# Attention scores as full-height products in an attention-plus-experts layer on eight cores

### What is the reference?

```python
xn = layernorm(x)                                  # x: (4, 512, 256)
# attention: 16 query heads of 16, one key head and one value head
qkv = xn @ w_attn                                  # q 256, k 16, v 16 columns
q, k = rotary(q), rotary(k)
attn = softmax(q @ k.T * 16 ** -0.5)
a = (attn @ v).transpose(0, 2, 1, 3).reshape(B, T, E) @ w_out
# 32 experts of width 96; top 8 of softmax(xn @ gate_kernel), normalised to sum 1
f = sum over chosen e of weight_e * ((silu(xn @ gate_e) * (xn @ up_e)) @ down_e)
return x + a + f
```

### What was edited?

- S and sT: the key stack is transposed into `kz`, two copies of 128 rows, one with the lower 64 rows zero and one with the upper 64 zero. Each product contracts over all 128 rows, where it contracted over 64; a unit of the ring has two products of 512 columns. The ring has two slots of two banks (three of one bank before), and the `pv` bank is gone into it.
- Maxima: VectorE writes them into the token-major query stack `qa`, which TensorE transposes a second time (`Tm`); the transposes of the maxima (`T2`) and their DMAs are gone.
- Chunks go in pairs through tanh, products, weighting and halves; RAWS 5 to 6, SLOTS 9 to 8.
- The identity is made by GpSimd and not loaded. The routing weights are transposed once (`wq`) and spread by VectorE's `stream_shuffle`, eight times; the way through HBM is gone.
- The input's own two blocks come in one DMA; the cos/sin table is issued earlier; the lists of steps are written out instead of planned, in another order.

```diff
-SLOTS = 9
-RAWS = 5
-RINGS = 3
-HBUF = 4
-WARM = 20
+SLOTS = 8
+RAWS = 6
+RINGS = 2
+GBUF, HBUF = 3, 3
+WARM = 18
...
-        kT = sb("kT", [P, T], F32R)
-        qT = sb("qT", [P, QSLOTS, 2, TOK], F32R)
+        kz = sb("kz", [P, 2, T], F32R)
+        qT, qTm = sb("qT", [P, 2, 2, TOK], F32R), sb("qTm", [P, 2, 2, TOK], F32R)
...
-        ring = [psum(f"ring{i}") for i in range(RINGS)]
+        ring = [psum(f"ring{i}", 2) for i in range(RINGS)]
...
-                elif name == "ident":
-                    sp.dma_start(identf[:], ident).then_inc(ident_in, 16)
...
-                elif name == "maxima":
-
-                    q = at[0]
-                    wait_emptied(sp, ("T2", q))
-                    for pair in range(2):
-                        sp.dma_start(qT[M_AT:M_AT + HS + 1:HS, q % QSLOTS, pair, :].bitcast(F32),
-                                     nmaxT[2 * pair:2 * pair + 2, q % 2, :].bitcast(F32)).then_inc(maxima_in, 16)
...
+            nc.gpsimd.affine_select(identf[:], ones, pattern=[[-1, P]], compare_op=ALU.is_equal, fill=0.0, base=0,
+                                    channel_multiplier=1).then_inc(fixed, 1)
...
+                    nc.scalar.activation(kz[0:HS, 0, :], slot(("kT",))[0:HS, 0:T], ACT.Copy).then_inc(khi_done, 1)
+                    nc.scalar.activation(kz[HS:P, 1, :], slot(("kT",))[HS:P, 0:T], ACT.Copy).then_inc(ring_by_act, 1)
...
+                elif name == "shuffle":
+                    g = at[0]
+                    wait_emptied(dve, ("wq",))
+                    nc.vector.stream_shuffle(wb[:, g, :], wT[:], mask=[g] * VW).then_inc(shuffle_done, 1)
...
-                    largest = nmax[:, q % 2, n // 2 % 2, n // 4, n % 2:n % 2 + 1].bitcast(F32R)
-                    nc.vector.tensor_reduce(largest, bank(("S", q, n))[:], AX.X, ALU.max, negate=True).then_inc(ring_by_dve, 1)
+                    head, b = QH * q + n // 2 * 2, n % 2
+                    scores = slot(("S", q, n))[:].rearrange("p (m t) -> p m t", m=2)
+                    nc.vector.tensor_reduce(qa[:, b, head:head + 2, M_AT].bitcast(F32R), scores, AX.X, ALU.max, negate=True
+                                            ).then_inc(ring_by_dve, 1)
...
-                    pair, b, rows = n // 4, n // 2 % 2, slice(n % 2 * HS, (n % 2 + 1) * HS)
-                    pe.matmul(dst[:], qT[rows, q % QSLOTS, pair, b * P:(b + 1) * P], kT[rows, :], start=True, stop=True
-                              ).then_inc(ring_full, 1)
+                    pair, b = n // 2, n % 2
+                    for m in range(2):
+                        mm = pe.matmul(dst[:, m * T:(m + 1) * T], qT[:, q % 2, pair, b * P:(b + 1) * P], kz[:, m, :], start=True,
+                                       stop=True)
+                    mm.then_inc(ring_full, 1)
...
-                    pair, rows = n % QH // 2, slice(n % 2 * HS, (n % 2 + 1) * HS)
-                    for j in range(2):
-                        kb = n // QH * 2 + j
-                        mm = pe.matmul(dst[:, j * TOK:(j + 1) * TOK], kT[rows, kb * P:(kb + 1) * P], qT[rows, q % QSLOTS, pair, :],
-                                       start=True, stop=True)
+                    wait_emptied(pe, ("Tm", q))
+                    for i in range(2):
+                        kb = n % 2 * 2 + i
+                        mm = pe.matmul(dst[:, i * T:(i + 1) * T], kz[:, n // 2, kb * P:(kb + 1) * P], flat(qTm[:, q % 2]), start=True,
+                                       stop=True)
                     mm.then_inc(ring_full, 1)
```

More of the change, by code:

```diff
@@ L38 @@
 NCH = NG * GR
+NPAIR = NCH // 2
 PIECE = DC * GR * P
@@ L41 @@
 PIECES = 3 * NG
-SLOTS = 9
-POOL_PIECES = (1, 2, 5, 6, 8, 9, 10, 11, 12, 15, 18, 19, 20, 23)
-DVE_CHUNKS = (6, 7, 9, 14, 16, 17, 18, 20, 23)
-RAWS = 5
+SLOTS = 8
+RAWS = 6
+RINGS = 2
 FBANKS = 3
-RINGS = 3
-HBUF = 4
-WARM = 20
+GBUF, HBUF = 3, 3
+WARM = 18
 QPARTS = (slice(0, QH), slice(QH, H))
[L53 to L61, removed]
+FIXED = 8
 SCALE = HD ** -0.5
 EPS = 1e-5
[L68 to L72, removed]
[6 rows of a table removed]
[L79 to L97, removed]
-}
@@ L101, in plan @@
[L101 to L157, removed]
@@ L168, in ring_units @@
+EMPTIED = {("act", "take"): lambda at: at, ("act", "x_other"): lambda at: ("xT_other",), ("act", "exp"): lambda at: ("sT", *at),
+           ("act", "pvs"): lambda at: ("PV", *at), ("dve", "max"): lambda at: ("S", *at), ("dve", "o_tok"): lambda at: ("turn", *at),
+           ("dve", "o_lo"): lambda at: ("oT", *at)}
 def ring_units():
-    emptied = {}
-    for engine in ("act", "dve"):
+    emptied, n = {}, {"act": 0, "dve": 0}
+    for engine in n:
         for name, *at in STEPS[engine]:
-            if (engine, name) in KINDS and "proj" not in at:
-                emptied[KINDS[engine, name](tuple(at))] = engine, 1 + sum(of == engine for of, _ in emptied.values())
+            if name == "x_lo" and at[0] == OB - 1:
+                unit = ("xT", 0)
+            elif (engine, name) == ("act", "take") and at[0] == "proj":
+                emptied["proj", 0] = "proj", OB
+                continue
+            elif (engine, name) in EMPTIED:
+                unit = EMPTIED[engine, name](tuple(at))
+            else:
+                continue
+            n[engine] += 1
+            emptied[unit] = engine, n[engine]
@@ L175, in ring_units, with counts @@
     order = [step for step in STEPS["pe"] if step in emptied]
-    return {step: (n, *emptied[step]) for n, step in enumerate(order)}, order
+    return {step: (i, *emptied[step]) for i, step in enumerate(order)}, order
 UNITS, UNIT_AT = ring_units()
-def counts(name):
-    return {at[0]: 1 + sum(n == name for n, *_ in STEPS[engine][:place]) for engine in ("dve", "pool")
+def counts(name, engines=("dve", "pool")):
+    return {at[0] if at else 0: 1 + sum(n == name for n, *_ in STEPS[engine][:place]) for engine in engines
@@ L185, in counts @@
             for place, (n, *at) in enumerate(STEPS[engine]) if n == name}
-LO_COUNT, HID_COUNT, HLO_COUNT = counts("lo"), counts("hid"), counts("h_lo")
-def program(nc, x, w_proj, w_out, experts, cos_sin, ident, spread, out):
+HI_COUNT, LO_COUNT, HID_COUNT, HLO_COUNT = counts("hi", ("act",)), counts("lo"), counts("hid"), counts("h_lo")
+SHUFFLE_COUNT = counts("shuffle")
+POOL_PIECES = {at[0] for name, *at in STEPS["pool"] if name == "lo"}
+POOL_HID = {at[0] for name, *at in STEPS["pool"] if name == "hid"}
@@ L192, in program @@
+POOL_HLO = {at[0] for name, *at in STEPS["pool"] if name == "h_lo"}
+INTO_ACC = [step for step in STEPS["pe"] if step[0] in ("down", "out")]
+def program(nc, x, w_proj, w_out, experts, cos_sin, out):
     with ExitStack() as ctx:
@@ L219, in program @@
+        qT, qTm = sb("qT", [P, 2, 2, TOK], F32R), sb("qTm", [P, 2, 2, TOK], F32R)
         v1 = sb("v1", [P, KB, VW])
-        probs = sb("probs", [P, 2, QH, KB, TOK])
-        pvs = sb("pvs", [P, 2, TOK])
-        orec, o_tok = sb("orec", [P, 2, OB, QH]), sb("o_tok", [P, OB, D])
+        probs = sb("probs", [P, 2, 2, KB, 2, TOK])
+        x_other, ones = probs[:, 1, 0, 0], probs[:, 0, 0, 0, 0, 0:P]
+        pvs = sb("pvs", [P, QUADS, TOK])
+        orec, o_tok = sb("orec", [P, 2, 2 * OB * QH]), sb("o_tok", [P, OB, D])
@@ L230, in program @@
+        nsum, nrec, sel, wgt = sb("nsum", [P, OB]), sb("nrec", [P, OB]), sb("sel", [P, OB, E]), sb("wgt", [P, OB, P])
+        wT, wb = sb("wT", [P, TOK]), sb("wb", [P, NG, TOK])
         raw = sb("raw", [P, RAWS, PIECE])
         e_hi, e_lo = sb("e_hi", [P, SLOTS, PIECE], F32R), sb("e_lo", [P, SLOTS, PIECE], F32R)
-        th, sg, hid = (sb(n, [P, 2, TOK]) for n in ("th", "sg", "hid"))
-        gu = sb("gu", [P, HBUF, TOK])
-        h_hi, h_lo = sb("h_hi", [P, HBUF, TOK], F32R), sb("h_lo", [P, HBUF, TOK], F32R)
@@ L242, in program @@
-        other_in, w_in, wo_in, ident_in, cs_in, out_done = sems("other_in w_in wo_in ident_in cs_in out_done")
-        own_in = sems(" ".join(f"own_in{b}" for b in range(OB)))
-        raw_in = sems(" ".join(f"raw_in{i}" for i in range(RAWS)))
-        fixed, bn_done, mv_done, veps_done, rstd_done, xn_done, xhi_done = sems(
-            "fixed bn_done mv_done veps_done rstd_done xn_done xhi_done")
-        proj_full, proj_taken, wT_out, maxima_in = sems("proj_full proj_taken wT_out maxima_in")
@@ L254, in program @@
-        lmax_done, lsub_done, ex_done, top8_done, rest_done, nsum_done, nrec_done, selneg_done, wgt_done, wide_done = sems(
-            "lmax_done lsub_done ex_done top8_done rest_done nsum_done nrec_done selneg_done wgt_done wide_done")
+        acc = psum("acc")
+        zero_done, own_in, other_in, w_in, wo_in, cs_in, out_done = sems("zero_done own_in other_in w_in wo_in cs_in out_done")
+        raw_in = sems(" ".join(f"raw_in{i}" for i in range(RAWS)))
+        fixed, bn_done, mv_done, veps_done, rstd_done, xn_done, xT_full, xhi_done = sems(
+            "fixed bn_done mv_done veps_done rstd_done xn_done xT_full xhi_done")
@@ L277, in emptied, with wait_emptied, f_bank @@
```

(218 more changed lines are left out.)

335 lines of the change are left out of this document (165 added, 170 removed), and 17 rows, old and new, of tables (START, STEPS).

### What does the profiler show before the change?

One profiled execution on the slowest core, in us unless ns is written; L12 is line 12 of the kernel. 1 busy time (PEld: TensorE's weight loads), 2 busy tenths in 40 slices (PEclk: granted clock), 3 DMA queues, 4 the chain that ended last, 5 costly groups with the idle time before them and its releaser, 6 DMA issues.

```text
span 129.0 us, 2828 instructions; the slowest of 8 cores (124.6 to 129.0 us)
## 1 busy us (share of the span) xinstructions
PE 113.6 (88%) x760; PEld 90.3 (70%) x760; DVE 77.8 (60%) x163; ACT 66.3 (51%) x135; POOL 57.8 (45%) x66
## 2 busy tenths in 40 slices
PE   5729983999946995999999999999999999999980
PEld 5627883987834784976676876776768788787980
DVE  0458889888924486456887355748255563581741
ACT  0066583588322345547573954574757739572320
POOL 3128692299049819935224066420772301082510
PEclk9975698599995599689999999999999999999997
DMA  2799483125665851600064000383003000000002
GB/s 70 154 335 261 176 239 88 47 51 92 179 138 160 172 192 55 241 4 0 1 238 133 0 0 8 105 260 90 34 8 119 4 0 0 5 0 3 0 5 84
DMA packets 5098, 12.09 MB, mean 94 GB/s; under 512 B 559, under 2 KB 1371, under 8 KB 5083
## 3 DMA queue, kind: packets, MB, share of 16 engines
q1 hardware_dynamic: 5083, 11.91, 32.1%
HBM read 11.60 MB, written 0.29 MB: 92 GB/s over the span
## 4 chain that ended last, share of the span: by engine, by line
PE 64%; DMA 20%; SPq 4%; issue 4%; POOL 3%; DVE 1%; ACT 1%; DVEq 0%; POOLq 0%; ACTq 0%
PE ffn L694 24%; PE acc L674 13%; PE ring L802 10%; DMA cs<-cos_sin 7%; PE pv L815 6%; DMA wb<-spread 6%; PE ring L790 5%; DMA qT<-nmaxT 5%; DMA spread<-wT 2%; PE ring L772 2%; SPq L363 1%; POOL e_lo L422 1%; PE ring L780 1%; POOL q_sin L309 1%; PE ring L823 1%
## 5 line engine op out<-in xcount | busy, mean ns | idle before, releaser
L622 DVE TENSOR_REDUCE nmax<-ring 128x1 fp32r<-128x512 f32 x32 | 21.6, 688 | 17.7 <-PE ring L790 9.4
L422 POOL TENSOR_TENSOR e_lo<-raw,e_hi 128x768 fp32r<-128x768 f32 x14 | 26.0, 1862 | 12.9 <-ACT e_hi L444 12.8
L499 ACT ACTIVATE probs<-ring 128x512 f32<-128x512 f32 x32 | 19.1, 597 | 17.4 <-PE ring L802 17.3
L331 POOL TENSOR_TENSOR hid<-gu,wb 128x256 f32<-128x256 f32 x15 | 10.9, 731 | 36.0 <-DVE gu L652 14.7
L694 PE MATMUL ffn<-x_hi,e_hi 128*128 128x256 f32 x96 | 24.2, 335 | 0.0
L694 PE MATMUL ffn<-x_hi,e_lo 128*128 128x256 f32 x96 | 20.4, 296 | 2.7 <-POOL e_lo L422 2.7
L444 ACT ACTIVATE e_hi<-raw 128x768 fp32r<-128x768 f32 x24 | 19.9, 838 | 0.9 <-DMA raw<-experts 0.7
L694 PE MATMUL ffn<-x_lo,e_hi 128*128 128x256 f32 x96 | 20.1, 292 | 0.0
L694 PEld LDWEIGHTS ffn<-x_hi,e_hi 128*128 128x128 f32 x96 | 15.3, 200 | 6.5 <-issue 4.4
L694 PEld LDWEIGHTS ffn<-x_hi,e_lo 128*128 128x128 f32 x96 | 15.8, 202 | 2.9 <-issue 2.9
L802 PE MATMUL ring<-qT,kT 64*128 64x256 f32 x64 | 16.1, 331 | 1.3 <-DMA qT<-nmaxT 1.3
(11 more groups left out here) (107 smaller groups left out, 148.1 us busy)
## 6 DMA issues: line engine op xcount, KB each, us to landing
raw<-experts SPq DMA_DIRECT2D x24, 384.0 KB, 5.0
wb<-spread SPq DMA_DIRECT2D x1, 640.0 KB
w_raw<-w_proj SPq DMA_DIRECT2D x1, 320.0 KB, 5.3
xs<-x SPq DMA_DIRECT2D x2, 128.0 KB, 2.8
xs<-x SPq DMA_DIRECT2D x1, 256.0 KB, 5.7
wo_raw<-w_out SPq DMA_DIRECT2D x1, 256.0 KB, 9.1
wb<-spread SPq DMA_DIRECT2D x1, 256.0 KB
out<-xs SPq DMA_DIRECT2D x2, 128.0 KB, 1.9
```

The costliest lines, as they stand in the source:

```text
L331: on.tensor_tensor(hid[:, i % 2, :], gu[:, i % HBUF, :], wb[:, i // GR, :], ALU.mult).then_inc(done, 1)
L422: nc.gpsimd.tensor_tensor(e_lo[:, k % SLOTS, :], raw[:, k % RAWS, :], e_hi[:, k % SLOTS, :].bitcast(F32), ALU.subtract).then_inc(lo_by_poo ...
L499: nc.scalar.activation(flat(probs[:, q % 2, head, kbs, :]), bank(("sT", q, n))[:], ACT.Exp, scale=SCALE).then_inc(ring_by_act, 1)
L622: nc.vector.tensor_reduce(largest, bank(("S", q, n))[:], AX.X, ALU.max, negate=True).then_inc(ring_by_dve, 1)
```

### How long did it take before?

| what | value |
|---|---|
| time, two runs | 131.17 us median (130.69 to 131.65) |
| profiled execution | 130.51 us; span of its slowest core 129.0 us |
| busy, TensorE / VectorE / ScalarE / GpSimd | 113.6 / 77.8 / 66.3 / 57.8 us |
| granted TensorE clock, mean of the core | 0.915 |
| 10 to 20 us | TensorE busy 8.60, clock 0.75 |
| 20 to 30 us | TensorE busy 8.57, clock 0.83 |
| 30 to 40 us | TensorE busy 7.30, clock 0.94 |
| 40 to 50 us | TensorE busy 9.15, clock 0.72 |
| 50 to 60 us | TensorE busy 9.53, clock 0.83 |
| each 10 us from 60 to 120 us | TensorE busy 10.00, clock 1.00 |

### What did the forecast say?

TensorE's work bounds about 57 to 122 us, waits and a lowered clock the time before. Minus 13.5, 8, 5 and 2, plus 1.5, make minus 27; with 8 given back, 131.2 - 27 + 8 = 112.0 us, from 103 to 122.

### Did it help?

The edit saved 15.6% of the run time.

| | before | after |
|---|---|---|
| time, median | 132.28 us (130.69 to 133.33, 10 runs) | 113.12 us (110.80 to 117.11, 11 runs) |
| ratio to before | | 0.844, 95% interval 0.839 to 0.850 |
| profiled span of the slowest core | 129.0 us | 109.3 us |
| TensorE busy | 113.6 us | 96.8 us |
| VectorE / ScalarE / GpSimd busy | 77.8 / 66.3 / 57.8 us | 69.8 / 61.9 / 56.6 us |

A forecast was written before the change was run, and what follows sets the result against it.

The forecast's parts named there:

- half-height products are dear and full-height ones cheap: TensorE's dense stretch: two half-height products of 256 columns take 0.43 us, six full-height ones 0.71.
- a half-height column costs twice a full one: Score products on TensorE: 0.21 us per half-height product of 256 columns against 0.12 full, nearly twice per column.
- the term of 21.5 us: Score products and transposed ones at full height: minus 13.5 us (27.5 to about 14) and minus 8 for going back.
- a way back in 40 places: Full-height products behind half-height ones: about 0.2 us more, given back in perhaps 40 of 64 places, minus 8 us.
- the DMAs' waits would give 7 us: Ahead of the dense stretch: 5 of 7.2 us of waits (identity, low half, maxima) go, plus 2 for the half clock.
- 8 us would be given back: Two score buffers instead of three, each held about 1.1 us in fixed order; TensorE may wait and lose clock: plus 8.
- a second transposition of the stacks cost 1.5: TensorE: 16 transposes at 0.59 us for four, where eight small ones and three for the weights go: plus 1.5 us.
- it was said to stay: VectorE, 78 us busy, stays near that: paired operations save fixed cost, eight shuffles add some.
- The rival that ended slower: Two slots make TensorE wait about 0.9 us per score unit, 29 us, ending at 133.5 or higher; slower: 0.04.

The follow-up runs named there:

- a single added product: Kernel after with one half-height product (64 rows, 256 columns) added ahead of each of 24 gate and up projections: median 119.43 us; ratio 0.888 from a single run.
- four in a row: Kernel after with four half-height products (64 rows, 256 columns) added ahead of each of 24 gate and up projections: 127.09 us, ratio 0.960.
- The single-chunk kernel: Kernel before with full-height score products and without the three DMA round trips (first group's weights for all, maxima not subtracted): 111.20 us, ratio 0.849.

### Why was the prediction right in its total and wrong in several of its terms?

The forecast was 112 us and the kernel took 113.1 (before: 132.3). The main cause of the gain is twofold, and each half was measured. With the score products put at full height and nothing else changed, the kernel before went to 0.924 of its time (10 us less, 121.0 for 131.0), since TensorE then no longer changes between 64-row and 128-row products. Without the three kinds of DMA (the identity, the maxima, the routing weights' way through HBM; the weights of one group then stand for all and the maxima are not subtracted) it went to 0.933 (8.8 us less). With both it went to 0.849, and the whole change to 0.844.

- **That half-height products are dear and full-height ones cheap: right.** The prediction read this from a unit of 512 columns at 0.43 us beside six full-height products of 256 columns at 0.71. Padding with zeros halved the contraction's useful rows and still shortened TensorE's busy time by 13.4 us (109.6 to 96.2, without the trips).
- **That a half-height column costs twice a full one: wrong, and with it the term of 21.5 us.** The column rate is the same. A unit of 512 columns took 0.43 us, one of 1024 in the same half of the rows 0.66; a single added product took 0.31 us and four in a row 0.66. What costs is the change of shape: 0.2 us inside a half-height stretch and 0.1 at each end. The prediction multiplied by 64 units of scores plus a way back in 40 places; the trace has 48 stretches, since some units stand together, and those in different halves of the rows overlap. Without the DMAs full height took 13.4 us off TensorE's time and 11.1 off the kernel's. With them it took 15.2 off TensorE's and 10 off the kernel's, as the wait for the maxima's DMA grew from 1.3 to 4.9 us.
- **That the DMAs' waits would give 7 us, 5 of waits and 2 of clock: near in its sum, not in its parts.** They gave 8.8 us alone and 9.8 on top of full height. In the trace without them 4.0 of the waits are gone, those on the low half and the maxima. The wait of 3.2 us for the identity gave nothing, as TensorE then waited 3.5 for the normalised input. The clock gave about 4: TensorE's busy time fell from 113.6 to 109.6 us for the same products, and the granted clock stayed full from about 30 us on, where it was 0.72 and 0.83 between 40 and 60 us before.
- **That 8 us would be given back, and a second transposition of the stacks cost 1.5: wrong.** With full height and without the DMAs the kernel before took 111.2 us, ratio 0.849, and the whole change has 0.844; beside that kernel nothing measurable was given back. In the trace after, TensorE waited 1.3 us in all for a slot of the two-slot ring (0.6 for an exponential, 0.7 for a maximum), where the full-height kernel without the DMAs, with three slots, waited 1.8 for its maxima. The transposes of the stacks and of the maxima kept TensorE busy for 5.2 us before (3.4 and 1.8) and for 4.9 after. VectorE's busy time fell from 77.8 to 69.8 us, where it was said to stay, in part because a maximum over 1024 elements takes 1.22 us and one over 512 took 0.69. The single-chunk kernel has less to do (one group's weights for all, maxima not subtracted), so pairs and order may have paid for work that it lacks; how much each brought was not separated.
- So the sum was minus 27 plus 8, and what happened is about minus 20 and no measurable return. The forecast total was near by luck: an overstated gain (21.5 us for the height, where it was 10 to 11) and an overstated loss (8, where none could be measured) cancelled.
- **The height was worth less in the new order.** The kernel after with its scores put back to half height took 116.9 us, ratio 0.881 against 0.844: full height is worth 4.8 us there and 10 in the kernel before. It has half as many units, each twice as long, so it changes shape 60 times and not 105, and in half of its units the products of the two halves of the rows run side by side. At half height the rest of the change is thus worth more (0.881, where the kernel before without the DMAs had 0.933, a difference of 6.8 us). The 45 changes fewer make 6.8 us at 0.15 each, an estimate that fits; no run changes the number of stretches alone. At full height that saving has nothing left to save.
- **The rival that ended slower did not happen.** In it TensorE waits for 32 reductions or exponentials with 0.9 us each, 29 us; those waits were 1.3 us. (Its sum, 131.2 - 27 + 29, is 133.2 and not 133.5.)

The Trainium skill, TensorEngine Tiling (Array Packing), Key Properties, says that changing the tiling mode drains TensorE and that different tiles can run in parallel. By the first, each change between 64-row and full products costs time: the traces agree, with 0.4 us for a stretch of two changes, though they do not show that it is a drain. By the second, two products in different halves overlap: the trace agrees, with 0.43 us for 1024 columns beside 0.66 in the same half. The Trainium skill, TensorE: Matmul & The Clock Gate, Why this matters for your kernels, has a single product over 32 rows take as long as one over 128; no run here has 32 rows, and for 64 the column rate agrees, with 0.117 us for 256 columns as at full height.

### What carries over to other kernels?

Before pricing short products, compare two lengths of the same shape: a fixed sum and a rate look alike in one row. Where products of another shape are scattered between full-sized ones, count the changes of shape, not the columns; either pad the operand with zeros to the full shape, or put the odd-shaped units next to each other in long runs. And when TensorE's work shrinks, look for the DMA that it will now reach too early: here 15.2 us less of TensorE's work gave 10 us while the maxima's DMA was there, and 13.4 us less gave 11.1 once it was gone. A wait whose cause is taken away may be followed by another as long: the identity's 3.2 us became 3.5 us for the input.

### What did the runs show of the hardware that was not expected?

- A stretch of 64-row products between full ones costs about 0.4 us beside its columns (0.1 ahead, 0.19 inside, 0.1 behind), and its columns run at the full rate (0.117 us for 256). Counted over the kernel, 89 changes of shape fewer took 13.4 us off TensorE's busy time, 0.15 each.
- Two 64-row products in different halves of the rows overlap: 1024 columns in 0.43 us.
- A DMA of 2 KB for the maxima took 5.9 us on the chain of the kernel before and 8.1 once TensorE's work was shorter, and ended at 50.3 and 50.8 us; beginning it earlier gained nothing.
- TensorE ran the same products in 113.6 us of busy time with the DMAs and in 109.6 without them; with them the granted clock was down again between 40 and 60 us, behind two waits of 2.7 and 1.3 us, and without them it stayed full from 30 us on.
- A `stream_shuffle` of 128 x 256 fp32 elements took 0.45 us on VectorE (3.1 busy for eight), in place of a broadcast through HBM whose two steps stood for 2.99 and 7.54 us on the chain.
